# Two-layer decoder on eight cores: the last query part divided from its PSUM bank, and products with upper token parts ahead of those with the rests

## The edit

For the last part only (`g == 3`, part 3) the bank is no longer copied by ACT: DVE reads numerator and denominator from the bank. `D3` goes out of three ACT lists. In four kinds of product the matmuls with the upper token parts are issued first and wait only for the upper parts; those with the rests come last, behind a wait for them.

```diff
-E11 E12 ... C0 R3 E30 D2 C1 E31 E32 E33 L080 C2 D3 C3 L090 L081      # ACT, attn0
+E11 E12 ... C0 R3 E30 D2 C1 E31 E32 E33 L080 C2 C3 L090 L081
-E13 E20 E21 E22 C0 E23 D1 R3 E30 E31 E32 C1 D2 E33 C2 D3 C3          # ACT, attn1
+E13 E20 E21 E22 C0 E23 D1 R3 E30 E31 E32 C1 D2 E33 C2 C3
-t113 r2 ... r3 t300 t301 t302 t303 D2 t310 t311 t312 t313 D3 L191    # ACT, head
+t113 r2 ... r3 t300 t301 t302 t303 D2 t310 t311 t312 t313 L191
@@ attention_tensor, fill("P..")
-            if g == 0:
-                for t in ("T0", "T1"):
-                    wait_fill(t)
...
+            if g == 0:
+                for t in ("T0", "T1"):
+                    pe.wait_ge(s.part_hi, Fill(layer, t).upper)
+            for c in range(KC):
+                for n, stat in enumerate((w_hi, w_lo)):
+                    nc.tensor.matmul(bank[:, 0:S], stat[:, c, :], m.yt_hi[:, c, :], start=(c == 0 and n == 0), stop=False)
             if g == 0:
                 for t in ("T0", "T1"):
                     wait_fill(t)
-            for c in range(KC):
-                for n, (stat, mov) in enumerate(three(...)):
+            for c in range(KC):
+                ins = nc.tensor.matmul(bank[:, 0:S], w_hi[:, c, :], m.yt_lo[:, c, :], start=False, stop=(c == KC - 1))
@@ attention_vector
     def normalise(g):
-        v.wait_ge(s.sums_taken, base + g + 1)
+        num, den = a.taken[:, g % 2, 0:S], a.taken[:, g % 2, S:2 * S]
+        if g == KC - 1:
+            num, den = a.num, a.den
+            v.wait_ge(s.pv_done, base + g + 1)
+        else:
+            v.wait_ge(s.sums_taken, base + g + 1 - layer)
...
-        nc.vector.reciprocal(a.rden, a.taken[:, g % 2, S:2 * S]).then_inc(s.rden_ready, 1)
+        nc.vector.reciprocal(a.rden, den).then_inc(s.rden_ready, 1)
@@ feature_tensor, scores(i, e)
-            pe.wait_ge(s.fy_lo, i + 1)
-        for n, (stat, mov) in enumerate(((m.c_hi, m.y_hi), (m.c_lo, m.y_hi), (m.c_hi, m.y_lo))):
...
+            pe.wait_ge(s.fy_hi, i + 1)
+        for n, stat in enumerate((m.c_hi, m.c_lo)):
+            nc.tensor.matmul(f.A[e][:, :], stat[:, i, cols], m.y_hi[:, i, :], start=(i == 0 and n == 0), stop=False)
+        if i == 0:
+            return
+        if e == 0:
+            pe.wait_ge(s.fy_lo, NT)
+        for k in range(NT):
+            ins = nc.tensor.matmul(f.A[e][:, :], m.c_hi[:, k, cols], m.y_lo[:, k, :], start=False, stop=(k == NT - 1))
@@ head_tensor, scores(v, n)
-            pe.wait_ge(s.hy_lo, u + 1)
+            pe.wait_ge(s.hy_hi, u + 1)
...
+            if k == 2 and n == 0 and half == 0:
+                pe.wait_ge(s.hy_lo, u + 1)
@@ head_vector, quotient(part)
-        v.wait_ge(s.h_taken, part + 1)
-        nc.vector.reciprocal(h.rden, h.taken[:, part % 2, S:2 * S]).then_inc(s.h_rden, 1)
+        num, den = h.taken[:, part % 2, 0:S], h.taken[:, part % 2, S:2 * S]
+        if part == 3:
+            num, den = h.num, h.den
+            v.wait_ge(s.h_sums, 2 * part + 2)
+        else:
+            v.wait_ge(s.h_taken, part + 1)
+        nc.vector.reciprocal(h.rden, den).then_inc(s.h_rden, 1)
@@ expert_tensor, up(t)
         if t == 0:
-            pe.wait_ge(s.g_lo, NT)
+            pe.wait_ge(s.g_hi, NT)
...
+                for k, w in enumerate((w_hi, w_lo)):
+                    nc.tensor.matmul(bank[t % 2][:, 0:S], w[which][:, c, :], m.yt_hi[:, c, :], start=(c == 0 and k == 0),
+                                     stop=False)
+            if t == 0 and which == 0:
+                pe.wait_ge(s.g_lo, NT)
+            for c in range(KC):
+                ins = nc.tensor.matmul(bank[t % 2][:, 0:S], w_hi[which][:, c, :], m.yt_lo[:, c, :], start=False,
+                                       stop=(c == KC - 1))
```

More of the change, by code:

```diff
@@ L111 @@
 T0 T1 L000 L010 P00 L011 P01 P10 L020 L001 P11 c0 P02 P12 R0 L030 E00 c1 E01 L021 L031 P03 E02 P13 R1 E03 L050 E10
-E11 E12 L040 L051 V0 V1 E13 L060 L041 R2 D0 E20 E21 E22 E23 D1 C0 R3 E30 D2 C1 E31 E32 E33 L080 C2 D3 C3 L090 L081
+E11 E12 L040 L051 V0 V1 E13 L060 L041 R2 D0 E20 E21 E22 E23 D1 C0 R3 E30 D2 C1 E31 E32 E33 L080 C2 C3 L090 L081
 """.split(),
@@ L162 @@
 y0 y1 L170 L171 r0 L180 t000 t001 t002 t003 t010 t011 t012 t013 r1 L181 t100 t101 t102 t103 D0 L190 t110 t111 t112
-t113 r2 t200 t201 t202 t203 D1 t210 t211 t212 t213 r3 t300 t301 t302 t303 D2 t310 t311 t312 t313 D3 L191
+t113 r2 t200 t201 t202 t203 D1 t210 t211 t212 t213 r3 t300 t301 t302 t303 D2 t310 t311 t312 t313 L191
 """.split(),
@@ L741, in wait_sums_taken @@
         summed = issued(layer, item, "W")
-        if summed:
-            pe.wait_ge(s.sums_taken, summed)
+        if summed and summed % KC == 0:
+            pe.wait_ge(s.heads_ready, summed)
+        elif summed:
+            pe.wait_ge(s.sums_taken, summed - layer)
     def fill(item):
@@ L758, in fill @@
             w, g = at
+            half, cols = g // 2, slice(g % 2 * P, (g % 2 + 1) * P)
+            if g % 2 == 0:
+                pe.wait_ge(*converted(s, a.weights + w, half))
+            w_hi, w_lo = m.qk_hi[:, w, half, :, cols], m.qk_lo[:, w, half, :, cols]
+            if g == 0:
[4 more added lines that the diff above has]
+                    nc.tensor.matmul(bank[:, 0:S], stat[:, c, :], m.yt_hi[:, c, :], start=(c == 0 and n == 0), stop=False)
             if g == 0:
@@ L761, in fill @@
                     wait_fill(t)
-            half, cols = g // 2, slice(g % 2 * P, (g % 2 + 1) * P)
-            if g % 2 == 0:
-                pe.wait_ge(*converted(s, a.weights + w, half))
             for c in range(KC):
[L766 to L769, removed]
+                ins = nc.tensor.matmul(bank[:, 0:S], w_hi[:, c, :], m.yt_lo[:, c, :], start=False, stop=(c == KC - 1))
         else:
@@ L996, in normalise @@
     def normalise(g):
-        v.wait_ge(s.sums_taken, base + g + 1)
+        num, den = a.taken[:, g % 2, 0:S], a.taken[:, g % 2, S:2 * S]
[4 more added lines that the diff above has]
+            v.wait_ge(s.sums_taken, base + g + 1 - layer)
         if g >= 2:
             v.wait_ge(s.heads_upper, base + g - 1)
-        nc.vector.reciprocal(a.rden, a.taken[:, g % 2, S:2 * S]).then_inc(s.rden_ready, 1)
+        nc.vector.reciprocal(a.rden, den).then_inc(s.rden_ready, 1)
         v.wait_ge(s.rden_ready, base + g + 1)
-        nc.vector.tensor_tensor(a.heads[:, g % 2, :], a.taken[:, g % 2, 0:S], a.rden, ALU.mult).then_inc(s.heads_ready, 1)
+        nc.vector.tensor_tensor(a.heads[:, g % 2, :], num, a.rden, ALU.mult).then_inc(s.heads_ready, 1)
     def lower_heads(g):
@@ L1076, in scores @@
         if e == 0:
-            pe.wait_ge(s.fy_lo, i + 1)
-        for n, (stat, mov) in enumerate(((m.c_hi, m.y_hi), (m.c_lo, m.y_hi), (m.c_hi, m.y_lo))):
[L1079 to L1082, removed]
+            pe.wait_ge(s.fy_hi, i + 1)
[7 more added lines that the diff above has]
+            ins = nc.tensor.matmul(f.A[e][:, :], m.c_hi[:, k, cols], m.y_lo[:, k, :], start=False, stop=(k == NT - 1))
+        ins.then_inc(s.fs_full, 1)
     def sums(e):
@@ L1461, in quotient @@
         cols = slice(half * S, (half + 1) * S)
-        v.wait_ge(s.h_taken, part + 1)
-        nc.vector.reciprocal(h.rden, h.taken[:, part % 2, S:2 * S]).then_inc(s.h_rden, 1)
+        num, den = h.taken[:, part % 2, 0:S], h.taken[:, part % 2, S:2 * S]
[5 more added lines that the diff above has]
+        nc.vector.reciprocal(h.rden, den).then_inc(s.h_rden, 1)
         v.wait_ge(s.h_rden, part + 1)
-        nc.vector.tensor_tensor(h.quot, h.taken[:, part % 2, 0:S], h.rden, ALU.mult).then_inc(s.h_quot, 1)
+        nc.vector.tensor_tensor(h.quot, num, h.rden, ALU.mult).then_inc(s.h_quot, 1)
         v.wait_ge(s.h_quot, part + 1)
@@ L1580, in up @@
             for c in range(KC):
-                for k, (w, y) in enumerate(((w_hi, m.yt_hi), (w_hi, m.yt_lo), (w_lo, m.yt_hi))):
-                    ins = nc.tensor.matmul(bank[t % 2][:, 0:S], w[which][:, c, :], y[:, c, :],
-                                           start=(c == 0 and k == 0), stop=(c == KC - 1 and k == 2))
+                for k, w in enumerate((w_hi, w_lo)):
[6 more added lines that the diff above has]
+                                       stop=(c == KC - 1))
             ins.then_inc(full, 1)
```

## The program it belongs to

```
x = x + L0_attn(layernorm(x))      # causal, 16 heads of 32
x = x + L0_xattn(layernorm(x))     # "feature": softmax over features, against the context
x = x + L0_ffn(layernorm(x))       # "mlp": gated GELU, fp8 weights
x = x + L1_attn(layernorm(x))      # 16 heads of 32, no mask
x = x + L1_xattn(layernorm(x))     # "head": 8 heads; here keys and values are the context
x = x + L1_ffn(layernorm(x))       # "experts": 8 routed experts, top 2, plus shared ones

attention: softmax(q @ k.T * scale) @ v, heads joined, @ Wo + bo
softmax here: exp(scores - max) summed over keys; numerator and denominator are divided at the end
```

## Baseline

| | before |
|---|---|
| time, median of 3 runs (lowest, highest) | 349.6 us (348.55, 350.66) |
| profiled execution: its time / span of its slowest core | 348.33 us / 346.6 us |
| spans of the eight cores | 340.4 to 346.6 us |
| busy in the span: PE, DVE, ACT, POOL | 298.5, 217.1, 184.5, 78.5 us |
| chain that ended last: PE, DVE, ACT, issue, DMA, POOL | 58, 20, 10, 5, 4, 2% |
| granted PE clock, in 40 slices of 8.67 us | 0.9 or more in 37, 0.8 to 0.9 in three (104 to 165 us) |

### Profiler output for the unedited kernel

How to read it: one execution, slowest core, us unless ns; L and a number is a source line. 1 busy time by engine, 2 the same in 40 slices (tenths; PEclk the granted TensorE clock), 3 DMA queues, 4 the chain that set the end, 5 groups by cost and what they waited for, 6 DMA issues and landing times.

```text
span 346.6 us, 7684 instructions; the slowest of 8 cores (340.4 to 346.6 us)
## 1 busy us (share of the span) xinstructions
PE 298.5 (86%) x3192; PEld 201.9 (58%) x3192; DVE 217.1 (63%) x402; ACT 184.5 (53%) x282; POOL 78.5 (23%) x125
## 2 busy tenths in 40 slices
PE   2688878799985895977889999979999999999996
PEld 2466444545872584544465544569666767867782
DVE  3437547765389535256878677584776778763463
ACT  2447777747697633445524676631556645645420
POOL 5154920101200672393010000000000000037500
PEclk9999999999998999898999999999999999999999
DMA  7978859513970006808100000007265474700001
GB/s 190 293 249 233 315 162 306 217 48 119 282 269 0 0 9 243 298 2 296 72 2 0 4 2 2 2 2 275 91 213 191 145 268 167 293 2 0 3 0 61
DMA packets 10130, 46.14 MB, mean 133 GB/s; under 512 B 1376, under 2 KB 1392, under 8 KB 10096
## 3 DMA queue, kind: packets, MB, share of 16 engines
q1 hardware_dynamic: 10096, 45.65, 39.4%
HBM read 45.12 MB, written 0.52 MB: 132 GB/s over the span
## 4 chain that ended last, share of the span: by engine, by line
PE 58%; DVE 20%; ACT 10%; issue 5%; DMA 4%; POOL 2%; SPq 0%; ACTq 0%; DVEq 0%
PE bank L1582 19%; PE bank L1596 10%; PE bank L768 7%; PE bank L1346 3%; PE bank L1390 3%; DVE sb_work L1001 3%; PE bank L776 3%; DMA sb_stage<-attn_w 3%; PE bank L794 2%; PE bank L1370 2%; ACT sb_freg L440 2%; POOL sb_wreg L463 2%; PE bank L860 1%; DVE sb_bn L569 1%; DVE sb_wreg L449 1%
## 5 line engine op out<-in xcount | busy, mean ns | idle before, releaser
L463 POOL TENSOR_TENSOR sb_wreg<-sb_stage,sb_wreg 128x256 bf16<-128x256 f32 (+1 forms) x64 | 44.8, 734 | 127.2 <-ACT sb_wreg L438 126.5
L1582 PE MATMUL bank<-sb_yhi_reg,sb_freg 128*128 128x256 bf16 x256 | 43.6, 273 | 0.7 <-DVE sb_ylo_reg L1667 0.7
L438 ACT CAST sb_wreg<-sb_stage 128x1024 bf16<-128x1024 f32 (+1 forms) x28 | 33.9, 1230 | 8.1 <-PE bank L1596 6.3
L1582 PE MATMUL bank<-sb_ylo_reg,sb_freg 128*128 128x256 bf16 x128 | 34.9, 273 | 0.0
L607 PE MATMUL bank<-sb_ident 128*128 128x128 bf16 x440 | 29.3, 222 | 5.0 <-DVE sb_bn L569 4.7
L1582 PE MATMUL bank<-sb_yhi_reg,sb_wreg 128*128 128x256 bf16 x184 | 31.8, 273 | 1.4 <-DVE sb_work L1726 0.9
L768 PE MATMUL bank<-sb_yhi_reg,sb_wreg 128*128 128x256 bf16 x128 | 27.2, 307 | 6.6 <-DVE sb_wreg L449 1.7
L607 PEld LDWEIGHTS bank<-sb_ident 128*128 128x128 bf16 x440 | 26.1, 99 | 9.9 <-DVE sb_bn L569 5.9
L585 POOL TENSOR_TENSOR sb_rstd<-sb_var,sb_neghalf 128x1 f32<-128x1 f32 x12 | 7.6, 637 | 106.4 <-DVE sb_var L573 106.4
L1582 PEld LDWEIGHTS bank<-sb_yhi_reg,sb_freg 128*128 128x128 bf16 x256 | 25.0, 98 | 4.6 <-DVE sb_ylo_reg L1667 0.9
L449 DVE TENSOR_TENSOR sb_freg<-sb_stage,sb_freg 128x1536 bf16<-128x1536 f32 x12 | 20.9, 1754 | 6.9 <-ACT sb_freg L438 6.9
(11 more groups left out here) (185 smaller groups left out, 626.4 us busy)
## 6 DMA issues: line engine op xcount, KB each, us to landing
sb_stage<-moe_w SPq DMA_DIRECT2D x28, 768.0 KB, 5.7
sb_stage<-mlp_w SPq DMA_DIRECT2D x16, 768.0 KB, 9.5
sb_stage<-attn_w SPq DMA_DIRECT2D x16, 512.0 KB, 10.8
sb_x<-x SPq DMA_DIRECT2D x2, 256.0 KB, 2.9
sb_bias_o<-attn_bo SPq DMA_DIRECT2D x1, 512.0 KB, 13.5
sb_context<-ctx SPq DMA_DIRECT2D x1, 512.0 KB, 15.3
sb_ct<-ctx_t SPq DMA_DIRECT2D x1, 512.0 KB, 17.0
out<-sb_x SPq DMA_DIRECT2D x2, 256.0 KB, 2.1
```

Source lines behind the costliest of these rows:

```text
L438: nc.scalar.copy(there[0], whole).then_inc(s.hi[n], 1)
L463: ins = nc.gpsimd.tensor_tensor(there[1][:, at], whole[:, at], there[0][:, at], ALU.subtract)
L1582: ins = nc.tensor.matmul(bank[t % 2][:, 0:S], w[which][:, c, :], y[:, c, :], start=(c == 0 and k == 0), stop=(c == KC - 1 and k == 2))
```

## Forecast, written ahead of the run

Seams between stages were taken as a serial chain where only waits count, no engine short of throughput. Terms 0.6 + 0.35 + 0.7 + 0.25 + 0.25 + 0.45 = 2.6 us; with losses on the way 347.2 us, range 345.9 to 349.2.

## Measured

Run time went down by 0.77%.

| | before | after |
|---|---|---|
| time, median (runs) | 349.83 us (12) | 347.48 us (12) |
| ratio after to before, 95% interval | | 0.9923 [0.9898, 0.9948] |
| profiled execution: its time / span of its slowest core | 348.33 / 346.6 us | 347.7 / 346.0 us |
| spans of the eight cores | 340.4 to 346.6 us | 338.5 to 346.0 us |
| busy: PE, DVE, ACT | 298.5, 217.1, 184.5 us | 298.0, 216.4, 183.2 us |

The account below looks back on a forecast made before the run.

Parts of the forecast that it names:

- losses on the way: At weights that arrive no earlier: could take a third of the 2.6 us gain; the forecast time was 347.2 us.
- The copies: ACT's copy of the last sums: removal gains 0 in both attentions, 0.6 us in head, where it is a chain link.
- Feature, early start: Feature's first product: PE starts earlier, bounded by its 0.36 us idle time before it; 0.35 us in the sum.
- Feature, twelve products before the first maximum in place of fifteen: In feature the first maximum comes after 12 matmuls, not 15, at 0.23 us each: 0.7 us more.
- The second attention: Early start of its first product, bounded by PE's 0.27 us idle time before it; 0.25 us in the sum.
- Head, early start: Head's first product: gain bounded by PE's 0.27 us idle time before it; 0.25 us in the sum.
- Experts: Early start: 0.73 us PE idle time, 0.3 let be lost since ACT and DVE start no earlier; 0.45 us.
- a first attention: Early start of products in the first attention: it waits for its split weights, so 0 gain.
- The way to a slower time: Clock falls to 0.85 in three more page slices: plus 3.9 less 2.6 us, ending at 350.9; chance of slower 0.05.

## Afterwards

### Why the prediction was right, and which terms of its sum were off

The forecast was 347.2 us, faster, from a sum of 2.6 us taken down to 2.4 for losses on the way; measured were 347.48 us and a ratio of 0.9923 [0.9898, 0.9948], which is 2.7 us. The main cause of the gain is that PE no longer waits at the start of a stage for the rests of the tokens: with the new order of products alone the stages lost 2.6 us together and the kernel took 0.9943 [0.9904, 0.9981] of the time before, with the division from the bank alone 0.9995 [0.997, 1.002] and 0.6 to 0.7 us of the stages. The mean span of the eight cores, over the same runs, fell by 2.2 ± 0.5 us with the order alone and by 0.8 ± 0.5 us with the division alone. The sum of stages stood on the right waits; its number came as near as it did partly by luck, as the last terms show.

- **The copies.** The prediction counted 0 for both attention layers and 0.6 us for head, since in the attention layers DVE is busy with the third part until the last sums' copy has ended. With the division from the bank alone the attention stages changed by 0.06 and 0.01 us, head by 0.60. This was read from rows of the first attention alone: DVE's earlier step ended at 60.00 us and the reciprocal started at 59.98. It held, in the second attention too, where the step ended at 171.76 us and the reciprocal started at 171.75.
- **Feature, early start: 0.35 forecast, 0.50 measured**, by the kernel that starts early but keeps its three products together (17.82 to 17.32 us).
- **Feature, twelve products before the first maximum in place of fifteen: 0.7 forecast, 0.66 measured** (17.32 to 16.66 us). The forecast took 3.41 us / 15 = 0.23 us for one product, which counts the tail of the last one; from start to start they lie 0.217 us apart. Together 1.16 us, the largest term, and it was still there in head and experts, whose lengths do not depend on it; with feature alone put back the ratio was 0.9968 [0.9936, 1.0].
- **The second attention: 0.25 forecast, 0.46 to 0.57 measured at the same clock** (the shortest of eight cores, 56.03 to 55.46-55.57 us, all at a mean granted clock of 0.97 in the stage; the 55.40 us of another profile stands at 1.00). With experts this is the term that was most under-sized. The prediction bounded the gain by PE's idle time before the first product. That idle time is counted from the modelled end of the filler before it, but the next matmul can start 0.16 us before that end (from the filler's start to the first product 1.92 us before, 1.34 after, with 0.42 us of idle shown). It had also read the idle time on a core that shows 0.27 us, where half of the cores show 0.42. Feature's early start was under-sized by the same 0.16 us: 0.36 us of idle shown, the first product 0.52 us earlier.
- **Head, early start: 0.25 forecast, 0.22 measured.** The first product came 0.33 us earlier, so 0.1 us was lost on the way through the stage; no run shows where.
- **Experts: 0.45 forecast, 0.72 measured** (119.08 to 118.36 us). The prediction let 0.3 us be lost because ACT and DVE start no earlier with weights and gates. Nothing was lost: the stage shortened by nearly the whole of the 0.73 us for which PE had stood idle before its first product.
- **Losses on the way.** The cut from 2.6 to 2.4 us had no ground in a stage: none of the six grew (the mlp at 34.03 and 34.04 us). Terms too small and a cut without ground both made the forecast gain too small: the stages add up to 3.5 us (from 334.5 to 331.0 us), with a first attention 0.13 us shorter that had been put at 0. That the time still landed 0.3 us from the forecast is luck in part: the kernel gained about 0.8 us less than its stages.
- **The gap between 3.5 us and 2.7 us is not settled.** It lies inside the intervals of the ratios (1.8 to 3.6 us, and 1.0 to 4.2 us when the same kernel was timed again). The time is that of the slowest core, which is set by the first attention (58.7 to 63.9 us), the mlp (34.0 to 36.9) and the second attention (55.4 to 59.2), and they spread in this way in the kernels before, after and between. But the slowest core is not the whole of it: the mean span of the eight cores fell by 2.6 ± 0.8 us when the kernel was timed again, not by 3.5. The mean granted clock was lower by 0.0022 there, which is 0.75 us of 341 us at full speed, an estimate of the most that it can have cost; whether it cost that, no run shows. In the second attention the length does go with the clock: of 56 core traces (seven profiles), the 18 with a mean granted clock of 0.94 in that stage took 57.2 to 58.9 us, and 37 of the 38 at 0.97 or 1.00 took 55.4 to 57.0 (the last 59.2).
- **The way to a slower time**, a lower granted clock, did occur in the first profile of the kernel after: 0.81 for 7.5 or 15 us near 79 us on all eight cores, and for 5 us near 293 us on four, in places that had been at full clock before. Feature took 16.66 to 17.48 us in place of 16.66, and experts on those four cores 0.9 to 1.0 us more than on the others. In a profile of the same kernel from another series both places were at full clock, and the mean clock over cores and runs was 0.980 in the first series and 0.986 in the other, so this was not the work of the change alone, and it did not turn the result.

### What to carry to other kernels

Before a copy is taken out, look at when its reader was free: here two of three copies cost nothing because the reading engine ended another step within 0.1 us of the copy, and only the third was worth its 0.6 us. Where operands come in an upper part and a rest, put all products of the upper parts ahead of the first wait for a rest; it costs no work, pays the idle time before the first product, and pays again (0.66 us here) where it brings the first finished sum forward. To judge changes of half a per cent on eight cores, compare the length of each stage between two events in the traces of single runs: in three stages those agreed within 0.02 us from core to core wherever the granted clock was the same, with a few exceptions of up to 0.2 us, while the time of the slowest core needed a dozen runs for an interval of half a per cent. Then look at the mean span of all cores as well: it showed both parts of the change clear of noise, and also that the whole gained less than its stages.

### What the runs showed of the hardware

- The first attention took 61.93 us on core 4 before and 58.89 us on core 1, and the 3.0 us are lost in its first 36 products and not at the weights: on core 4 twelve products of 256 columns took 2.73 us at 11.45 us from the start and 24 took 4.63 us at 15.26 us, on core 1 1.48 and 2.81 us. From 25.48 us on, 24 such products took 2.79 us on core 4 too, 0.12 us each in place of the 0.23 of its first twelve, although the profile grants the full clock in both places. First core 4, then core 1:

```profile
11.45 2.73 PE bank L768 x12
...
15.26 4.63 PE bank L768 x24
...
25.48 2.79 PE bank L768 x24
```
```profile
11.52 1.48 PE bank L768 x12
...
14.07 2.81 PE bank L768 x24
```

- A matmul that follows fillers can start before their modelled end, here by 0.16 us in feature and the second attention, by 0.07 us in head and not at all in experts. The idle time printed before it understates by that much how far an earlier operand can bring it forward: 0.36, 0.42, 0.27 and 0.73 us were printed, 0.52, 0.58, 0.33 and 0.73 us gained.
- The granted clock of one execution stood at 0.81 for 5 to 15 us on all cores of a die at about the same time, beside the places at 0.50 that every profile has.
- A float32 reciprocal of 256 columns took 1.75 us on DVE whether it read SBUF or a PSUM bank.
